# An embedding tower with pairwise products on one core: layers as 32-column strips inside the product units, and four more tables picked for the last tile

## The chip, the cores and the metric

The kernel runs on one NeuronCore of a Trainium2 chip. The metric is the time of one execution on the device in microseconds, the median of several runs. TensorE multiplies, VectorE and ScalarE copy and apply the layers' biases, GpSimd issues the gathers, SyncE most other transfers.

## What is computed

2048 samples each look up 26 embedding rows of 128 numbers in 26 tables (1,000 to 125,000 rows). With one dense row they make 27 features; all 351 pairwise dot products, together with the dense row, go through two layers with ReLU and a last dot product.

```python
e = jnp.stack([tbl_0[ids[:, 0]], ..., tbl_25[ids[:, 25]]], axis=1)
all_emb = jnp.concatenate([r_bottom_output[:, None, :], e], axis=1)      # 2048 x 27 x 128
gram = jnp.einsum('bfd,bgd->bfg', all_emb, all_emb)
z = gram[:, _TRIU_I, _TRIU_J]                                            # 2048 x 351
h = jnp.concatenate([z, r_bottom_output], axis=1)
h = jnp.maximum(h @ W_top1 + b_top1, 0.0)                                # 479 -> 512
h = jnp.maximum(h @ W_top2 + b_top2, 0.0)                                # 512 -> 256
y = h @ W_top3                                                           # 256 -> 1
```

All of it is float32.

## The kernel before

**Tiles and chunks.** The batch is cut into 16 tiles of 128 samples (t = 0 to 15). The layers work on chunks of two tiles (256 columns), c = 0 to 6, and the last two tiles are chunks 7 and 8 of their own (L65).

**Steps.** All work is a list STEPS (L246), written out by hand, which every engine walks in order, doing its own part of each step. Each kind of step:

- *pick(p)* (L575): ten small tables (HOT, L20) are kept on chip, each as a high and a low part. One pick reads the rows of one table for up to four tiles (a block of the table's starts, L21 to L23) with one-hot matmuls: 8 or 10 cuts of 125 table rows, two matmuls each (L588, L589). VectorE makes the one-hots (L432), ScalarE copies the result to hotT (L494). At its end a pick spreads the indices for the pick after next (L561).
- *turn(t, g)* (L597): GpSimd gathers 128 rows of each of four tables (L361); a turn transposes the four (L604) and ScalarE copies them to embT (L502). There are 16 tables in four groups that are always gathered; in tiles 0, 1, 14 and 15 (EXTRA, L35) a fifth group takes four of the ten small tables, which are then not picked for these tiles.
- *stage(t)* (L506, ScalarE only): after the second product unit of tile t - 1, copy the picked rows of tile t from hotT and the dense rows from botT to embT (L518, L520). It waits for botT (L512) and for the products of the tile before.
- *gram(t, u)* (L608), called a product unit here: 64 samples, each a 27 x 27 product of 32 columns of weights, written to one of four strips of 32 partitions (L621). TensorE treats each float32 matmul as two, so the trace shows 128. A unit waits until the last turn is copied and the tile is staged (L616, L617). ScalarE copies unit 0, VectorE unit 1 to gram (L367).
- *hidden1(c, y)*, y = 0 and 1, (L626) and *hidden2(c)* (L647): the layers. Each is eight matmuls of 128 columns of weights and 256 columns of samples, 16 in the trace (L638 and L642, L657). The bias and ReLU are L394 on VectorE and L396 on ScalarE.
- *y(c)* (L662), the result step: eight matmuls of 32 columns of weights, to four strips (L670).

Picks and turns share three PSUM banks (featP, L558), product units, layers and results three others (workP, L569): the step three later of the same kind waits for the copy.

**Order.** In the window of tile t (L204) the turns alternate with picks and layers; the two product units stand at its end, with a pick or a layer between them. hidden1(c, 0) runs one tile after the chunk's last tile, hidden1(c, 1), hidden2(c) and y(c) two tiles after it.

**SyncE** (L333) writes a chunk's products to memory after its last product unit and reads them back, reordered, to zT (L318); after hidden1(c, 1) has ended it loads botT for chunk c + 2 into the same half (L337 to L339).

Of the kernel before, what the change touches and what calls it, by code (L numbers as in the profile page):

```python
# [5 lines left out]
P = 128  # L6
# [5 lines left out]
H1, H2 = 512, 256  # L12
NT = BATCH // P
Q = 4
# [6 lines left out]
ODD_A, ODD_B = [2, 4, 8, 12], [2, 6, 10]  # L21
# [13 lines left out]
EXTRA = {0: 1, 1: 1, 14: 1, 15: 1}  # L35
# [68 lines left out]
def dlrm_tower(nc, bottom, ids, hot_ids, tables, w1, b1, w2, b2, w3, scratch, out):  # L104
# [7 lines left out]
    with ExitStack() as ctx:  # L112
# [75 lines left out]
        def tower_steps(t):  # L188

            steps = []  # L190
            for c, tiles in enumerate(CHUNKS[:LAST - 2]):
                if t == tiles[-1] + 1:
                    steps += [("hidden1", c, 0)]
                if t == tiles[-1] + 2:
                    steps += [("hidden1", c, 1)] + ([("hidden2", c, 0), ("y", c, 0)] if c < LAST - 3 else [])
            return steps
# [6 lines left out]

        def window(t):  # L204

            picks = [x for x in picks_from(t + 1) if t != 1 or x not in picks_from(2)[:2]]
            tower = tower_steps(t)
            late = [x for x in tower if x[0] == "y"]
            tower = [x for x in tower if x[0] != "y"]
            steps = []  # L210
            if t % 2 == 0:
                steps = picks + tower
            else:
                while picks or tower:
                    steps += picks[:1] + tower[:1]
                    picks, tower = picks[1:], tower[1:]
            steps, middle = steps[:-1], steps[-1:]
# [16 lines left out]
        def last_windows():  # L234

            c = LAST - 3
            rows = turns(NT - 2)
            steps = rows[:2] + [("hidden2", c, 0)] + rows[2:] + [("gram", NT - 2, 0), ("y", c, 0), ("gram", NT - 2, 1)]
            rows = turns(NT - 1)
            steps += rows[:3] + [("hidden1", c + 1, 0)] + rows[3:]  # L240
            steps += [("gram", NT - 1, 0), ("hidden1", c + 1, 1), ("gram", NT - 1, 1)]
# [310 lines left out]
        def _(pe):  # L552
# [73 lines left out]
            def hidden1(c, y):  # L626

                step = ("hidden1", c, y)
                n = len(CHUNKS[c]) * P
                half, cols = part(c)  # L630
                wait_work_free(step)
                if y == 0:
                    pe.wait_ge(weights_in, 16 * 5)
                    pe.wait_ge(bottom_in[half], 16 * ((c - (c == LAST)) // 2 + 1))
                for k in range(2):
                    col = slice((2 * y + k) * P, (2 * y + k + 1) * P)
                    acc = workP[:, work_at(step), k * CN:k * CN + n]
                    nc.tensor.matmul(acc, w1_sb[:, 3, col], botT[:, half, cols], start=True, stop=False)  # L638
                    if y == k == 0:
                        pe.wait_ge(z_in[c % 2], 16 * 3 * (c // 2 + 1))  # L640
                    for kt in range(3):
                        last = nc.tensor.matmul(acc, w1_sb[0:K, kt, col], zT[0:K, kt, cols],  # L642
                                                start=False, stop=kt == 2)
                        if k == 1 and kt == 2:
                            last.then_inc(work_full, 1)
# [86 lines left out]
```

## Time and profile before

| | |
|---|---|
| runs | 383.94, 386.55, 390.65 us; median 386.55 |
| span of the profiled execution | 382.8 us |
| TensorE, matmuls | 344.8 us busy, 90% |
| TensorE, weight loads | 296.7 us, 78% |
| VectorE | 225.6 us, 59% |
| ScalarE | 133.2 us, 35% |
| GpSimd | 260.8 us, 68% |
| TensorE clock granted | 0.994 of full speed over the span |

In the profile PE is TensorE's matmuls, PEld its weight loads, which overlap them, DVE VectorE, ACT ScalarE, POOL GpSimd, SPq SyncE's queue. Times are microseconds from the start of the span. The end of a matmul is modelled, so its duration is longer than the distance to the next one; distances between starts are the better measure.

### The profile page before, as it was taken

Reading aid. Unit: us, or ns where it says so; the run is one execution under the profiler, and the core shown is the slowest. Engines: PE = TensorE matmul, PEld = TensorE weight load, DVE = VectorE, ACT = ScalarE, POOL = GpSimd, SP = SyncE. Lnnn points to the kernel's source line nnn. Section 1 sums busy time; section 2 is a strip of 40 time slices with the busy share of each in tenths; the row PEclk is TensorE's granted clock in tenths of the full one; section 3 lists DMA queues with packets and bytes.
Section 4 is the critical chain, followed back from the end, with each engine's and each line's share of the span. In section 5 each row is a group of like instructions: output and inputs, shape, how many; then the busy total and the mean of one; then the engine's idle time right before and its main releaser. Section 6 shows DMA issues by size and latency. Waiting matters only on the chain.

```text
span 382.8 us, 12761 instructions
## 1 busy us (share of the span) xinstructions
PE 344.8 (90%) x5800; PEld 296.7 (78%) x5800; DVE 225.6 (59%) x181; ACT 133.2 (35%) x237; POOL 260.8 (68%) x280
## 2 busy tenths in 40 slices
PE   0677799899999999999999999999999989987975
PEld 0666687678887878878888877889888979876865
DVE  4799399999466655669666383647535705410121
ACT  2762453342251425124152334205252435155000
POOL 6777778777777777777777777777777777770000
PEclk9999899999999999999999999999999999999999
DMA  7966214456222532226322362225322632264130
GB/s 211 240 186 137 56 50 109 130 167 159 61 60 67 129 98 57 63 58 136 92 59 69 77 151 59 62 57 123 107 59 69 134 97 68 54 139 96 34 53 2
DMA packets 44602, 36.71 MB, mean 96 GB/s; under 512 B 33324, under 2 KB 38390, under 8 KB 44548
## 3 DMA queue, kind: packets, MB, share of 16 engines
q1 hardware_dynamic: 34169, 17.79, 19.7%
q0 software_dynamic: 8704, 17.84, 17.8%
q8 instruction: 46, 0.75, 0.8%
q10 hardware_dynamic: 1675, 0.26, 0.4%
q14 instruction: 8, 0.07, 0.1%
HBM read 29.67 MB, written 6.20 MB: 94 GB/s over the span
## 4 chain that ended last, share of the span: by engine, by line
PE 78%; DVE 8%; DMA 5%; issue 4%; ACT 3%; SPq 1%; ACTq 1%; DVEq 0%
PE featP L588 18%; PE featP L589 17%; PE workP L621 14%; PE workP L642 10%; PE workP L657 7%; PE featP L604 7%; DVE onehot L432 5%; PE workP L638 4%; DVE hot_lo L447 3%; PE idsP L561 2%; DMA embT<-table 2%; DMA scratch<-gram 1%; DMA w_sb<-table 1%; DMA zT<-scratch 1%; PE workP L670 1%
## 5 line engine op out<-in xcount | busy, mean ns | idle before, releaser
L361 POOL DMA_INDIRECT rows<-table,idx_all x272 | 259.9, 956 | 84.1 <-issue 81.1
L432 DVE TENSOR_TENSOR onehot<-idsP,rowid 125x1536 fp32r<-125x1536 f32 (+4 forms) x115 | 188.2, 1689 | 26.8 <-PE featP L589 25.8
L588 PE MATMUL featP<-onehot,hot_hi 125*128 125x512 f32 (+2 forms) x406 | 145.1, 366 | 15.3 <-DVE hot_lo L447 7.6
L589 PE MATMUL featP<-onehot,hot_lo 125*128 125x512 f32 (+2 forms) x406 | 140.7, 355 | 0.0
L588 PEld LDWEIGHTS featP<-onehot,hot_hi 125*128 125x128 f32 x406 | 78.4, 193 | 25.9 <-DVE hot_lo L447 7.9
L589 PEld LDWEIGHTS featP<-onehot,hot_lo 125*128 125x128 f32 x406 | 78.5, 193 | 7.5
L621 PEld LDWEIGHTS workP<-embT 128*32 128x32 f32 x4096 | 46.0, 110 | 25.9 <-issue 23.2
L621 PE MATMUL workP<-embT 128*32 128x27 f32 x4096 | 55.6, 196 | 11.3 <-issue 6.0
L494 ACT COPY hotT<-featP 128x512 f32<-128x512 f32 (+3 forms) x49 | 22.7, 473 | 96.5 <-PE featP L589 96.5
L642 PE MATMUL workP<-zT,w_sb 126*128 126x256 f32 (+1 forms) x216 | 47.7, 356 | 0.7 <-DMA zT<-scratch 0.7
L518 ACT COPY embT<-hotT 128x512 f32<-128x512 f32 (+1 forms) x44 | 35.7, 877 | 32.6 <-PE workP L621 25.4
L502 ACT COPY embT<-featP 128x512 f32<-128x512 f32 x68 | 38.2, 595 | 21.7 <-PE featP L604 21.2
L367 DVE COPY gram<-workP 128x432 f32<-128x432 f32 x16 | 9.7, 607 | 59.6 <-PE workP L621 53.4
L642 PEld LDWEIGHTS workP<-zT,w_sb 126*128 126x128 f32 x216 | 37.6, 190 | 5.8 <-DMA zT<-scratch 1.4
L604 PE MATMUL featP<-ident,rows 128*128 128x128 f32 x272 | 38.1, 275 | 0.0
L604 PEld LDWEIGHTS featP<-ident,rows 128*128 128x128 f32 x272 | 31.4, 141 | 4.3 <-issue 0.9
L657 PE MATMUL workP<-h1T,w_sb 128*128 128x256 f32 (+1 forms) x144 | 29.8, 360 | 2.7 <-ACT ysb L367 1.9
L657 PEld LDWEIGHTS workP<-h1T,w_sb 128*128 128x128 f32 x144 | 24.6, 190 | 5.8 <-ACT h1T L396 2.0
L394 DVE TENSOR_SCALAR h1T<-workP,b_sb 128x256 f32<-128x256 f32 (+1 forms) x18 | 7.4, 450 | 36.5 <-PE workP L642 36.5
L394 DVE TENSOR_SCALAR h2T<-workP,b_sb 128x256 f32<-128x256 f32 (+1 forms) x18 | 7.4, 450 | 23.9 <-PE workP L657 23.9
L367 ACT COPY gram<-workP 128x432 f32<-128x432 f32 x16 | 8.3, 520 | 36.8 <-PE workP L621 36.8
L638 PE MATMUL workP<-botT,w_sb 128*128 128x256 f32 (+1 forms) x72 | 20.7, 369 | 0.0
(32 smaller groups left out, 96.8 us busy)
## 6 DMA issues: line engine op xcount, KB each, us to landing
scratch<-gram SPq DMA_DIRECT2D x28, 189.0 KB
rows<-table,idx_all POOLq DMA_INDIRECT x272
zT<-scratch SPq DMA_DIRECT2D x21, 126.0 KB
embT<-table SPq DMA_DIRECT2D x2, 560.0 KB
w_sb<-table SPq DMA_DIRECT2D x2, 560.0 KB
botT<-bottom SPq DMA_DIRECT2D x8, 128.0 KB, 2.4
w_sb<-w SPq DMA_DIRECT2D x1, 1024.0 KB
w_sb<-table SPq DMA_DIRECT2D x2, 448.0 KB
```

The source lines that it names most:

```text
L361: nc.gpsimd.indirect_dma_start(rows[:, slot, m, :], None, tables[(COLD + HOT)[GROUP * g + m]], bass.IndirectOffsetOnAxis(ap=idx_all[:, k, ...
L432: nc.vector.tensor_tensor(onehot[:, j % 3, 0:hi - lo, 0:cols], idsP[0:HP, p % 2, 0:cols].unsqueeze(1).to_broadcast([HP, hi - lo, cols]), r ...
L494: op = nc.scalar.copy(hotT[:, n, at:at + (b - a) * P], featP[:, feat_at(step), a * P:b * P])
L502: nc.scalar.copy(embT[:, :, GROUP * g:GROUP * (g + 1)], featP[:, feat_at(step), :].rearrange("p (f b) -> p b f", f=GROUP)).then_inc(feat_f ...
L518: nc.scalar.copy(embT[:, :, NCOLD + a:NCOLD + b], hotT[:, a:b, at:at + P].rearrange("p f b -> p b f"))
L588: nc.tensor.matmul(acc, hot_hi[n][:, c, :], columns, start=c == 0, stop=False)
L589: last = nc.tensor.matmul(acc, hot_lo[n][:, c, :], columns, start=False, stop=c == CUT[n] - 1)
L604: last = nc.tensor.transpose(featP[:, feat_at(step), m * P:(m + 1) * P], rows[:, k % ROWS_RING, m, :], ident[:])
L621: last = nc.tensor.matmul(workP[32 * q:32 * q + 32, work_at(step), m * NF:(m + 1) * NF], embT[:, b, :], embT[:, b, 0:NF], start=True, stop ...
L638: nc.tensor.matmul(acc, w1_sb[:, 3, col], botT[:, half, cols], start=True, stop=False)
L642: last = nc.tensor.matmul(acc, w1_sb[0:K, kt, col], zT[0:K, kt, cols], start=False, stop=kt == 2)
L657: last = nc.tensor.matmul(acc, w2_sb[:, k, o * P:(o + 1) * P], h1T[:, k, 0:n], start=k == 0, stop=k == H1 // P - 1)
```

## The change

1. Tables 2 and 3 of the list (ODD_B) start their blocks at tiles 2, 5, 8 and 12, not 2, 6 and 10. That makes 46 picks of 44.
2. Tile 15 has no fifth group of gathers. Its four tables are picked, in the block that begins at tile 12.
3. The layers of chunks 0 to 5 are no steps of their own for TensorE. hidden1(c, 0) and hidden1(c, 1) are computed inside the product units 0 and 1 of tile 2c + 3, hidden2(c) in two halves inside the units of tile 2c + 4. Every matmul with 128 columns of weights becomes four with 32 columns each, one per strip. Two blocks (hidden1) or one (a half of hidden2) stand ahead of the unit's own waits, the others between its products, every two or four groups. The later chunks keep the wide form.
4. y(c) moves into the window of tile 2c + 5, behind its second step.
5. In the last tile hidden1(6, 0) and hidden1(6, 1) stand together ahead of its last turn.

The order that comes out, for tiles 8 and 9 (before, then after):

```
y(2) turn pick turn pick turn turn gram(8,0) hidden1(3,0) gram(8,1)
turn pick turn hidden1(3,1) turn turn pick hidden2(3) gram(9,0) pick gram(9,1)

turn pick turn turn turn gram(8,0)+half of hidden2(2) pick gram(8,1)+half of hidden2(2)
turn turn y(2) turn turn hidden1(3,0)+gram(9,0) pick hidden1(3,1)+gram(9,1)
```

```diff
-ODD_A, ODD_B = [2, 4, 8, 12], [2, 6, 10]
+ODD_A, ODD_B = [2, 4, 8, 12], [2, 5, 8, 12]
-EXTRA = {0: 1, 1: 1, 14: 1, 15: 1}
+EXTRA = {0: 1, 1: 1, 14: 1}
...
+        FUSED = {}
+        for c in range(LAST - 2):
+            t = CHUNKS[c][-1] + 2
+            FUSED[("gram", t, 0)] = (("hidden1", c, 0), 0, 8)
+            FUSED[("gram", t, 1)] = (("hidden1", c, 1), 0, 8)
+            FUSED[("gram", t + 1, 0)] = (("hidden2", c, 0), 0, 4)
+            FUSED[("gram", t + 1, 1)] = (("hidden2", c, 0), 4, 8)
+        IN_GRAM = {step for step, _, _ in FUSED.values()}
...
             while len(rows) > 2:
-                mixed += rows[:1] + steps[:1]
-                rows, steps = rows[1:], steps[1:]
-            return mixed + rows + steps + [("gram", t, 0)] + middle + [("gram", t, 1)] + late
+                mixed += rows[:1] + picks[:-1][:1]
+                rows, picks = rows[1:], picks[:-1][1:] + picks[-1:]
+            steps = mixed + rows + picks[:-1] + unit(t, 0) + picks[-1:] + unit(t, 1)
+            y = [("y", CHUNK_OF[t] - 2, 0)] if t % 2 == 1 and CHUNK_OF[t] >= 2 else []
+            return steps[:2] + y + steps[2:]
...
             def gram_unit(t, u):
 
                 step = ("gram", t, u)
+                tower, first, end = FUSED.get(step, (None, 0, 0))
+                ahead = (end - first) // 4
+                if tower:
+                    if first == 0:
+                        wait_tower(tower)
+                    for j in range(first, first + ahead):
+                        tower_strips(tower, j)
                 wait_work_free(step)
...
+                between = {}
+                for j in range(first + ahead, end):
+                    between[(j - first - ahead + 1) * (G // 2) // (end - first - ahead + 1)] = j
                 for m in range(G // 2):
+                    if m in between:
+                        tower_strips(tower, between[m])
                     for q in range(Q):
...
+            def tower_strips(step, j):
+
+                k, i = j // 4, j % 4
+                n = len(CHUNKS[step[1]]) * P
+                for q in range(Q):
+                    strip = slice(32 * q, 32 * q + 32)
+                    weights, moving = operands(step, k, i, strip)
+                    last = nc.tensor.matmul(workP[strip, work_at(step), k * CN:k * CN + n], weights, moving,
+                                            start=i == 0, stop=i == 3)
+                if j == 7:
+                    last.then_inc(work_full, 1)
```

## Rows read from the trace of the kernel before

**Rows 1.** The page: busy time of each engine; shares of the chain.

```profile
PE 344.8 (90%) x5800; PEld 296.7 (78%) x5800; DVE 225.6 (59%) x181; ACT 133.2 (35%) x237; POOL 260.8 (68%) x280
...
PE 78%; DVE 8%; DMA 5%; issue 4%; ACT 3%; SPq 1%; ACTq 1%; DVEq 0%
```

**Rows 2.** Timeline (start, duration, engine, line, operation, count): last gather, last turns.

```profile
344.78 0.95 POOL L361 DMA_INDIRECT rows<-table,idx_all  x1 [0.30 <-issue]
...
351.69 1.04 PE L604 MATMUL featP<-ident,rows 128*128 128x128 f32 x8
```

**Rows 3.** Timeline of the first product unit of tile 4.

```profile
138.51 1.86 PE L621 MATMUL workP<-embT 128*32 128x27 f32 x128 [0.77 <-issue]
138.72 0.94 POOL L361 DMA_INDIRECT rows<-table,idx_all  x1 [0.30 <-issue]
139.35 0.59 PEld L621 LDWEIGHTS workP<-embT 128*32 128x32 f32 x56 [0.15 <-issue]
...
140.13 0.14 PEld L621 LDWEIGHTS workP<-embT 128*32 128x32 f32 x2 [0.18 <-issue]
...
140.30 0.70 PE L638 MATMUL workP<-botT,w_sb 128*128 128x256 f32 x2
```

**Rows 4.** Timeline of the first product unit of tile 15.

```profile
353.79 1.28 PE L621 MATMUL workP<-embT 128*32 128x27 f32 x128 [1.06 <-issue]
355.00 0.70 PE L638 MATMUL workP<-botT,w_sb 128*128 128x256 f32 x2
```

**Rows 5.** Windows of L621 alone: length, PE and PEld busy, clock, DMA share, GB/s.

```profile
139.24:139.34 0.10, 0.05 (x7) 0.00 (x0) 1.00 0.88 266
...
118.60:334.90 216.30, 39.16 (x2816) 31.87 (x2816) 1.00 0.34 85
```

**Rows 6.** Windows of one pick each; PE, PEld, DVE, ACT, POOL busy.

```profile
164.06:169.03 4.97, 4.97 (x26) 3.86 (x22) 2.78 (x2) 0.59 (x2) 3.75 (x5) 1.00 0.20 53
154.78:158.75 3.97, 3.97 (x20) 3.28 (x19) 3.97 (x3) 0.92 (x2) 2.87 (x4) 1.00 0.30 83
298.83:302.53 3.70, 3.70 (x24) 3.70 (x23) 1.96 (x3) 2.80 (x6) 2.79 (x4) 1.00 0.56 112
261.34:264.39 3.05, 3.05 (x20) 3.02 (x19) 3.04 (x3) 2.80 (x6) 2.44 (x3) 1.00 0.53 107
288.01:290.73 2.72, 2.72 (x24) 2.54 (x22) 1.70 (x2) 0.92 (x3) 2.11 (x3) 1.00 0.32 96
```

**Rows 7.** Chain that ended last: hidden2 behind a product unit, and behind a turn.

```profile
120.54 3.65 PE workP L657 x16
...
335.79 3.46 PE workP L657 x16
```

**Rows 8.** Timeline: result steps of 64 and 32 columns, next step of the first.

```profile
125.80 0.45 PE L670 MATMUL workP<-h2T,w_sb 128*32 128x64 f32 x16
126.19 0.66 PE L604 MATMUL featP<-ident,rows 128*128 128x128 f32 x4
...
372.42 0.36 PE L670 MATMUL workP<-h2T,w_sb 128*32 128x32 f32 x16 [0.79 <-DVE h2T L394]
```

**Rows 9.** Timeline of ScalarE: staging of tile 4, copy of its first turn.

```profile
126.07 2.47 ACT L518 COPY embT<-hotT 128x512 f32<-128x512 f32 x3 [4.67 <-PE workP L621]
...
128.77 0.58 ACT L502 COPY embT<-featP 128x512 f32<-128x512 f32 x1
```

**Rows 10.** Timeline of SyncE: load of botT for chunk 2.

```profile
113.15 0.34 SPq L296 DMA_DIRECT2D botT<-bottom  x1
```

**Rows 11.** Line L296, the loads of botT, issue to landing.

```profile
DMA to landing us min/median/max: 2.4/2.4/13.0
```

**Rows 12.** Timeline: end of tile 13's products, zT of chunk 6, end of tile 15's.

```profile
334.70 1.09 PE L604 MATMUL featP<-ident,rows 128*128 128x128 f32 x8
...
348.56 1.56 PE L642 MATMUL workP<-zT,w_sb 126*128 126x256 f32 x6 [0.67 <-DMA zT<-scratch]
...
359.87 1.35 PE L657 MATMUL workP<-h1T,w_sb 128*128 128x256 f32 x5
```

More of the change, by code:

```diff
@@ L184, in dlrm_tower @@
         y_stored = [sem(f"y_stored_{b}") for b in range(2)]
[L188 to L196, printed above, removed]
+        FUSED = {}
[6 more added lines that the diff above has]
+        IN_GRAM = {step for step, _, _ in FUSED.values()}
         def turns(t):
@@ L202, in picks_from, with unit @@
             return [("pick", p, 0) for p in range(NPICK) if PICKS[p][1] == t]
+        def unit(t, u):
+            step = ("gram", t, u)
+            if step not in FUSED:
+                return [step]
+            tower, _, end = FUSED[step]
+            return ([tower] if end == 8 else []) + [step]
         def window(t):
             picks = [x for x in picks_from(t + 1) if t != 1 or x not in picks_from(2)[:2]]
[L207 to L217, printed above, removed]
             rows = turns(t)
@@ L629, in hidden1, with operands @@
+            def operands(step, k, i, out):
+                kind, c, y = step
                 n = len(CHUNKS[c]) * P
                 half, cols = part(c)
[L631 to L645, printed above, removed]
@@ L647, in hidden2 @@
-            def hidden2(c):
-                step = ("hidden2", c, 0)
-                n = len(CHUNKS[c]) * P
-                wait_work_free(step)
-                wait_work_copied(pe, ("hidden1", c, 0))
-                wait_work_copied(pe, ("hidden1", c, 1))
-                for o in range(H2 // P):
-                    acc = workP[:, work_at(step), o * CN:o * CN + n]
-                    for k in range(H1 // P):
-                        last = nc.tensor.matmul(acc, w2_sb[:, k, o * P:(o + 1) * P], h1T[:, k, 0:n],
-                                                start=k == 0, stop=k == H1 // P - 1)
-                        if o == H2 // P - 1 and k == H1 // P - 1:
-                            last.then_inc(work_full, 1)
+                if kind == "hidden2":
+                    return w2_sb[:, i, k * P + out.start:k * P + out.stop], h1T[:, i, 0:n]
@@ new lines, in operands @@
+                at = (2 * y + k) * P
+                if i == 0:
+                    return w1_sb[:, 3, at + out.start:at + out.stop], botT[:, half, cols]
+                return w1_sb[0:K, i - 1, at + out.start:at + out.stop], zT[0:K, i - 1, cols]
+            def tower_strips(step, j):
[8 more added lines that the diff above has]
+                    last.then_inc(work_full, 1)
@@ L662, in result, with tower @@
+            def tower(step):
+                wait_tower(step)
+                for j in range(8):
+                    k, i = j // 4, j % 4
+                    n = len(CHUNKS[step[1]]) * P
+                    weights, moving = operands(step, k, i, slice(0, P))
+                    last = nc.tensor.matmul(workP[:, work_at(step), k * CN:k * CN + n], weights, moving,
+                                            start=i == 0, stop=i == 3)
+                last.then_inc(work_full, 1)
             def result(c):
@@ L684, in _ @@
                     gram_unit(x, y)
-                elif kind == "hidden1":
-                    hidden1(x, y)
-                elif kind == "hidden2":
-                    hidden2(x)
-                else:
+                elif kind == "y":
                     result(x)
+                elif step not in IN_GRAM:
+                    tower(step)
 def kernel(**inputs):
```

21 lines of the change are left out of this document (15 added, 6 removed).

## The prediction

> **What bounds the kernel now.** I read the page's busy times first, then the chain that ended last, then the waits of GpSimd, then stretches of the timeline. TensorE is busy 90% of a span of 382.8 us, and the chain runs through it for 78% of the span [rows 1]. So a microsecond taken from TensorE's queue is a microsecond of time, until another engine is late. The nearest is GpSimd: its gathers follow each other without a wait for anybody, 0.95 us of work and 0.30 of issue, up to 345.7 us [rows 2]. The turn that reads the last group is the second of the pair at 351.69, so it starts at 352.1, 6.4 us behind. Today the gathers do not set the end.
>
> The timeline of a product unit (64 products, which the trace shows as 128 matmuls, each with its weight load) shows where TensorE loses time in its queue. The unit at 138.51 takes 1.79 us to the next step, and its weight loads stop twice, before 139.35 and before 140.13 [rows 3]. The same 128 matmuls at 353.79, when no gather is issued any more, take 1.21 us to the next step at 355.00, with no hole [rows 4]. In 0.10 us of the first hole there is not one weight load [rows 5]; both holes begin within one gather, some 0.4 and 1.15 us behind its start at 138.72 [rows 3]. I read this as instruction supply: it is interrupted for about 0.25 us twice per gather, and a unit that eats 256 instructions in 1.1 us feels it, while a layer of 32 instructions in 3.46 us does not. Busy time over 22 units (tiles 3 to 13) is 39.2 us [rows 5] against 22 x 1.28 = 28.2 at the pace of [rows 4].
>
> **The change, part by part.** The sum is made against the profiled execution, 382.8 us; the median of the runs is 386.55, 3.75 more, which I carry over.
>
> *Picks, +4.4 us.* Tables 0 and 1 of the hot list pick their last block with three tiles, not two; tables 2 and 3 are cut into 3, 3, 4 and 3 tiles, not 4, 4 and 4. A pick costs, in windows that hold exactly one [rows 6]: ten cuts 4.97, 3.70 or 2.72 us for 4, 3 or 2 tiles, eight cuts 3.97 or 3.05 for 4 or 3, and for 2 an estimated 0.8 x 2.72 = 2.18. Table 0 (eight cuts): +0.9. Table 1 (ten): +0.98. Table 2 (eight): 3 x 3.05 + 3.97 - 3 x 3.97 = +1.2. Table 3 (ten): 3 x 3.70 + 4.97 - 3 x 4.97 = +1.2. Together 4.3, and 0.1 for the two further spreads of indices. VectorE makes the two further one-hots beside it, at 59% busy [rows 1]. What it saves, one turn (0.43 us) and four gathers, falls in the tail, below.
>
> *Layers as strips, -2.0 us.* A layer unit is eight blocks of two matmuls at 256 columns: 3.46 us, 0.216 per matmul, and 3.65 where it stands behind a product unit [rows 7]. Nine of the 17 units up to tile 13 pay this 0.2 for the change of width, which goes: -1.8, and some 0.2 more on the way back. Each block becomes eight strip matmuls. The only wide strips of before are those of the result step: 16 of 64 columns take 0.385 us from 125.80 to the next step, with the change of width behind them; busy, 16 of 64 columns show 0.45 and 16 of 32 columns 0.36 [rows 8]. One after the other the first 16 would need 16 x 0.054 = 0.86, so four do run together; four together would give 0.216 and some 0.12 for the change of width. The price of a block is thus 0.432 (four together, no loss) to (0.385 - 0.12) / 0.216 = 1.23 times that, 0.53. I take 0.432: half the columns save 0.09, not half of the time, so the excess is a cost of each small instruction, which 256 columns hide. The upper end would add 136 x 0.10 = 13.6 us.
>
> The Trainium skill (TensorE: Matmul & The Clock Gate, Measured speedup vs the span model) states 2.38 times for three column tiles of 512 columns. An estimate from that page, 3 / 2.38 = 1.26 per block, would add about 15 us. No run here yet shows it at this width.
>
> *Product units, -12.0 us.* Inside a fused unit of tiles 3 to 13 every two or four product groups are followed by a block of 0.43 us with 16 instructions, in which the queue fills again. A hole of 0.25 us should vanish behind it. 22 x (1.79 - 1.21) = 12.8; I keep back 0.8 for the hidden2 units, where four groups (64 instructions in 0.27 us) run between two blocks. Bounds: 0 if the supply is no better, 12.8.
>
> *Waits for ScalarE, +9.8 us.* Here something new is late. Picks and turns use three PSUM banks, so the third of them behind the first turn of a window needs that turn copied out. ScalarE first stages the tile from hotT: from its start at 126.07 to the end of the first turn's copy at 129.35, 3.16 us without the result's copy [rows 9]. So that bank is free 3.35 us after the turn starts. Staging an even tile also waits for botT. The load of it is issued when layer hidden1's second half has ended, at 113.15 for tile 4 [rows 10], and lands 2.4 us later [rows 11]. Before, that half stood in the middle of the window, 13 us ahead of the staging. After, it ends with the last product unit, right in front of it, so the even tiles 4 to 14 get their first bank at 5.6 us instead of 3.35. TensorE reaches the need for it after turn, pick, turn. Tile 4: at 5.6, 0.1 lost. Tile 6: at 4.7, 1.0. Tile 8: 0.15. Tile 10: at 3.8, 1.9. Tile 12: at 4.4, 1.2. Then come the turn copies, 0.59 each, ahead of the products: today a turn straight in front of a product unit leaves 0.77 us idle and 0.08 of modelled end, 0.85 (tiles 4, 8, 12, [rows 3]); one block ahead covers half. That leaves 0.4 (tile 6), 0.75 (8), 0.45 (10) and 0.85 (12), where the copies are late too; tile 2, with neither pick nor block, 0.85; tile 3, 0.3. In tiles 5 and 9 the window is turn, turn, result, turn, with no pick: the fourth turn waits from 1.9 to 3.4, and its copy delays the products by 0.7: 2.2 each. Sum 12.35, less 3 x 0.85 of today, 9.8.
>
> *Result steps, +1.2 us.* Before, they followed a product unit, at one width; now five stand between turns or picks and pay the change of width, some 0.25 each [rows 7].
>
> *Tail, -0.1 us.* From the end of tile 13's products to the end of tile 15's, before: 334.70 to 359.87 [rows 12]. After: five turns, of which the fourth waits for the bank to 4.9 us, the products with hidden2 in them to 12.4, two turns, result, turn to 14.3. There hidden1 of chunk 6 waits for zT, which lands 13.9 us behind the products (348.56, [rows 12]). Two halves to 21.5, one turn, the wait for its copy, 22.9, two units of 1.1: 25.1 against 25.2. The wait for zT covers botT's here. Behind 359.87 stand the write of the last products and the last layers, whose steps are the same. The last group is gathered 5 us earlier, but TensorE reads it no earlier: nothing.
>
> Sum: 4.4 - 2.0 - 12.0 + 9.8 + 1.2 - 0.1 = +1.3 us, span 384.1, median 387.9 us.
>
> **The rivals.**
> *The supply does not recover* (slower): the interruptions reach the fused units as they reach the bare ones, since one whole unit now has 384 instructions. For it: the longest holes are longer than a block. Against: bare layers show none. It decides once under half of the 12 us come back. 387.9 + 12 = 400 us.
> *Strips lose when side by side* (slower): 0.53 per block, +13.6 us, 401.5 us. For it: the result step [rows 8]. Against: its dependence on columns is weak. By the Trainium skill's figure above it would be about 403 us.
> *Products go faster than 1.21* (faster): with a full queue behind each block only streaming counts, 128 x 0.216 x 27 / 256 / 4 = 0.73 us, a further 22 x 0.48 = 10.6: 377.3 us. Against: the units at 353.79 had a microsecond of idle time to fill the queue [rows 4] and still took 1.21.
> *The gathers set the end*: four fewer give -5 us, 382.9. Against: the 6.4 us [rows 2].
>
> **How the numbers follow.** Forecast 0.60; supply 0.12; strips 0.12; fast products 0.12; gathers 0.04. A kernel like this can be told from no change at about 2%, 378.8 to 394.3 us. Faster: most of the fast products and a low tail of the forecast (stalls of ScalarE covered, -5): 0.15. Slower: both slow rivals and a little of the forecast: 0.25. Same: 0.60. Range 377 to 401: from the fast products to the strips at 0.53, cutting about half of either outer case. The forecast's own is 380 to 394.
>
> **What would show it.** Strips: from one block's first matmul to the next 0.43 us, no wait. Supply: a fused hidden1 unit lasts 4.6 to 4.7 us and no weight-load hole is left in it. ScalarE: staging of even tiles starts 2.3 us later and waits for botT, and TensorE shows 1.9 us of idle time in tile 10 and 1.5 in tiles 5 and 9. Picks: TensorE 4 us more on L588 and L589. GpSimd ends at 341. It would be wrong if hidden1 units last over 5.2 us, or if the idle time in front of picks and turns stays below 3 us in all.

## The result, and the profile after

The changed kernel takes 403.59 us in the median of 4 runs (402.58 to 406.94), the kernel before 386.69 beside it. The ratio is 1.049 with an interval of 1.043 to 1.054. The forecast was 387.9 us with a range of 377 to 401, so the time lies outside the range. (Medians below are over all runs of a kernel; the ratios, each against the runs of the kernel before beside it, leave out runs in a slower state, which is why one ratio under 1 stands beside a median above the one of before, and why the trace of a_shift64, which is of such a run, is not used.)

The two profiled executions differ by 19.6 us, the medians by 16.9. How long TensorE ran at half clock differs from execution to execution of one kernel: the profiled one of the changed kernel was granted 0.975 of the clock, which is 20.5 us at half clock, the other three 0.983 to 0.987, which is 10 to 14 us, and they took 402.6 to 406.9 us. So what is put down to half clock below holds for the traced execution.

The page of the changed kernel: span, busy times, granted clock in 40 slices, the queue that fetches instructions (packets, MB), shares of the chain.

```profile
span 402.4 us, 14580 instructions
...
PE 351.0 (87%) x6698; PEld 294.7 (73%) x6698; DVE 230.3 (57%) x186; ACT 133.2 (33%) x245; POOL 257.6 (64%) x276
...
PEclk9999899899999999999999998999999999969899
...
q8 instruction: 53, 0.87, 0.9%
...
PE 73%; DVE 7%; ACT 7%; DMA 6%; issue 6%; SPq 1%; DVEq 0%; ACTq 0%
```

Against [rows 1], TensorE is busy 6 us longer in a span 19.6 us longer, and "issue" and ScalarE each have a larger share of the chain. Of what TensorE waited for, first before and then after (us in total, times, longest):

```profile
PE workP L621 <- issue: 6.0, 9, 1.1
```

```profile
PE workP L631 <- issue: 12.8, 15, 2.1
PE featP L602 <- ACT embT L500: 7.0, 4, 3.0
```

The first of these is the surprise: product units in which nothing is waited for, and TensorE stands still all the same, up to 2.1 us at a time. I split the span by the kind of step that TensorE was in, from the first matmul of a step to the first of the next, summed over all steps of the two traces:

| steps | before | after | difference | forecast |
|---|---|---|---|---|
| picks (44, then 46) | 173.4 | 181.0 | +7.6 | +4.4 |
| turns (68, then 67), with the waits in and behind them | 41.1 | 52.2 | +11.1 | about +9.8 |
| products, hidden1, hidden2 | 149.8 | 150.6 | +0.8 | -14.0 |
| result steps (9) | 3.8 | 3.3 | -0.5 | +1.2 |
| ahead of the first step | | | +0.6 | 0 |

The forecast column puts the waits for ScalarE with the turns, where most of them show, and leaves out the tail's -0.1. Most of the miss is in the third row: 14.8 of the 18 us.

A fused unit that runs undisturbed is as forecast. These are windows of the changed kernel (length, then busy time of PE, PEld, DVE, ACT, POOL, the granted clock, DMA): a unit with half of hidden1 in it, and two of the stretches at half clock.

```profile
206.70:211.35 4.65, 4.65 (x193) 3.51 (x192) 2.48 (x2) 0.58 (x2) 3.68 (x4) 1.00 0.21 60
...
245.90:249.30 3.40, 3.40 (x80) 1.93 (x76) 0.00 (x0) 0.38 (x1) 2.49 (x4) 0.50 0.23 57
...
379.00:382.40 3.40, 3.40 (x8) 2.73 (x9) 0.61 (x1) 0.00 (x0) 0.00 (x0) 0.50 0.25 32
```

4.65 us is 3.46 of layer and 1.19 of products: four strips side by side cost what one wide matmul costs, and no short hole is left. Seven of the twelve hidden1 units take 4.65 to 4.66. The undisturbed hidden2 halves take 2.96 to 3.13. But not all are undisturbed. Here are the weight loads of tile 15's two product units:

```profile
374.16 1.45 PEld L631 LDWEIGHTS workP<-embT 128*32 128x32 f32 x136 [0.93 <-issue]
377.77 1.11 PEld L631 LDWEIGHTS workP<-embT 128*32 128x32 f32 x120 [2.17 <-issue]
```

No gather runs any more at 375, and no semaphore is waited for. What does run, besides small packets of SyncE's queue and one of 0.01 MB of q14, is one packet of q8, a queue that brings instructions. Its row in the DMA view of 375.1 to 376.5 us:

```profile
q8 instruction: 1, 0.02, 5.6%
```

The packets are 16 KB (0.87 MB in 53), and TensorE's instructions, its waits counted, are 13566 = 53.0 x 256; before they were 11760 = 45.9 x 256, for 46 packets:

```profile
q8 instruction: 46, 0.75, 0.8%
```

So a packet is a block of 256 of TensorE's instructions. I counted them in order of time, from 0. Every hole of over 0.45 us in a product unit, in both traces, stands in front of the instruction whose number is 193 more than a multiple of 256, that is at one and the same place of a block, and 1.24 to 1.61 us behind the end of a packet. The packet starts mostly 0.1 to 1.8 us behind the previous boundary and takes 0.9 to 1.4. Together some 3.4 us: where TensorE needed less for its 256 instructions and the packet came only then, it stood still until the block was there. Not every fast block is waited for: before, the boundaries at 120.79 and 261.21 stand only 2.06 and 2.15 us behind the ones ahead of them and cost under 0.2 us, because their packets had started 2.89 and 0.54 us ahead of those. A bare layer half has 32 instructions in 3.46 us, a product unit 256 in 1.2, a fused hidden1 unit 384 in 4.65, a fused hidden2 half 320 in 3.0. (Two of the expectations below count the last one too high.)

The Trainium skill (Runtime: NRT & Kernel Launch, Instruction fetch mechanics) states blocks of 16 KiB, 256 instructions, fetched over a DMA queue of the sequencer's own while the previous one is executed, and that the cost of a boundary is mostly hidden. The trace agrees on the size of the block; on the cost it differs, 2.07 us at this one boundary.

The chain of the changed kernel (start, length, what it goes through) shows the wait for botT ahead of tile 14's products, the hole in those products, and the hole of tile 15:

```profile
347.97 2.28 DMA botT<-bottom
350.31 1.44 ACT embT L516 x2
...
361.29 1.81 issue
...
375.70 2.07 issue
```

### The profile page after: what moved, and what is told of

Read it like the earlier page. It is cut to its first block, busy times and chain, and to the rows that moved or that the text cites. A ratio compares the mean times of both kernels' runs of the same rounds, so it can differ in the third digit from the quotient of the medians.

```text
span 402.4 us, 14580 instructions
## 1 busy us (share of the span) xinstructions
PE 351.0 (87%) x6698; PEld 294.7 (73%) x6698; DVE 230.3 (57%) x186; ACT 133.2 (33%) x245; POOL 257.6 (64%) x276
## 4 chain that ended last, share of the span: by engine, by line
PE 73%; DVE 7%; ACT 7%; DMA 6%; issue 6%; SPq 1%; DVEq 0%; ACTq 0%
PE workP L668 17%; PE featP L586 17%; PE featP L587 16%; PE workP L631 11%; PE workP L680 6%; PE featP L602 5%; DVE onehot L430 5%; ACT embT L516 4%; DMA botT<-bottom 2%; DMA embT<-table 2%; DVE hot_lo L445 2%; PE idsP L559 2%; DMA w_sb<-table 1%; ACT embT L500 1%; ACT embT L518 1%
## 5 line engine op out<-in xcount | busy, mean ns | idle before, releaser
L586 PE MATMUL featP<-onehot,hot_hi 125*128 125x384 f32 (+2 forms) x424 | 152.2, 366 | 16.4 <-DVE hot_lo L445 6.0
L587 PE MATMUL featP<-onehot,hot_lo 125*128 125x384 f32 (+2 forms) x424 | 147.3, 354 | 0.0
L631 PEld LDWEIGHTS workP<-embT 128*32 128x32 f32 x4096 | 71.9, 113 | 39.1 <-issue 24.7
L631 PE MATMUL workP<-embT 128*32 128x27 f32 x4096 | 69.2, 195 | 15.8 <-issue 12.8
L492 ACT COPY hotT<-featP 128x256 f32<-128x256 f32 (+3 forms) x57 | 23.8, 437 | 98.6 <-PE featP L587 98.6
L668 PE MATMUL workP<-zT,w_sb 126*32 126x256 f32 x576 | 43.9, 392 | 0.0
L602 PEld LDWEIGHTS featP<-ident,rows 128*128 128x128 f32 x268 | 30.9, 143 | 11.1 <-ACT embT L500 8.0
L668 PE MATMUL workP<-h1T,w_sb 128*32 128x256 f32 x384 | 34.0, 403 | 0.0
L559 PE MATMUL idsP<-hot_idf,identR 128*128 128x512 f32 (+2 forms) x46 | 16.7, 368 | 6.3 <-DVE hot_idf L418 6.3
L668 PEld LDWEIGHTS workP<-zT,w_sb 126*32 126x32 f32 x576 | 15.1, 112 | 2.1
L668 PE MATMUL workP<-botT,w_sb 128*32 128x256 f32 x192 | 15.3, 389 | 0.0
```

The lines of the kernel that those rows point to most:

```text
L492: op = nc.scalar.copy(hotT[:, n, at:at + (b - a) * P], featP[:, feat_at(step), a * P:b * P])
L559: nc.tensor.matmul(idsP[:, p % 2, 0:cols], identR[:, p:p + 1].to_broadcast([P, P]), hot_idf[:, 0:cols], start=True, stop=True).then_inc(sp ...
L586: nc.tensor.matmul(acc, hot_hi[n][:, c, :], columns, start=c == 0, stop=False)
L587: last = nc.tensor.matmul(acc, hot_lo[n][:, c, :], columns, start=False, stop=c == CUT[n] - 1)
L602: last = nc.tensor.transpose(featP[:, feat_at(step), m * P:(m + 1) * P], rows[:, k % ROWS_RING, m, :], ident[:])
L631: last = nc.tensor.matmul(workP[32 * q:32 * q + 32, work_at(step), m * NF:(m + 1) * NF], embT[:, b, :], embT[:, b, 0:NF], start=True, stop ...
```

## The experiments

All kernels in one table. "Idle at boundaries" is the sum over a kernel's trace of TensorE's idle times of over 0.2 us in front of an instruction of number 256 n + 193 that came within 1.75 us of the end of a fetch; "half clock" is the time within the span at which 0.5 of the clock was granted. "Rest" is the span less the first and less half of the second, so an estimate of what would be left if neither existed (at half clock a step takes at most twice as long, so half of that time is the most that it can cost, and the rest is a lower bound).

| kernel | median us | ratio to before | span | idle at boundaries | half clock | rest |
|---|---|---|---|---|---|---|
| before | 386.69 | | 382.8 | 1.6 | 4.3 | 379.0 |
| changed | 403.59 | 1.049 (1.043-1.054) | 402.4 | 10.8 | 20.5 | 381.4 |
| b_shift64 | 394.20 | 1.021 (1.013-1.030) | 390.7 | 6.3 | 11.3 | 378.8 |
| b_shift32 | 385.31 | 0.997 (0.993-1.002) | 385.9 | 5.1 | 10.2 | 375.7 |
| before_picks | 399.32 | 1.032 (1.024-1.041) | 400.2 | 6.2 | 20.9 | 383.7 |
| picks_shift64 | 399.73 | 1.037 (1.028-1.045) | 396.4 | 8.2 | 10.2 | 383.1 |
| b_strips | 397.36 | 1.030 (1.020-1.039) | 394.9 | 9.7 | 17.1 | 376.7 |
| strips_shift64 | 391.94 | 1.019 (1.009-1.030) | 389.5 | 7.3 | 7.5 | 378.5 |
| b_nogather | 373.26 | 0.965 (0.957-0.974) | 369.9 | 5.5 | 3.4 | 362.7 |
| shift128 | 397.44 | 1.034 (1.024-1.045) | 394.8 | 8.7 | 6.8 | 382.7 |
| a_shift64 | 401.48 | 1.036 (1.026-1.047) | | | | |
| wide | 398.61 | 1.032 (1.021-1.043) | 397.4 | 7.2 | 6.8 | 386.8 |
| bot3 | 396.91 | 1.029 (1.019-1.038) | 395.0 | 11.8 | 13.7 | 376.4 |
| unpick | 392.28 | 1.020 (1.010-1.029) | 390.6 | 11.0 | 10.2 | 374.4 |
| a_tail | 403.73 | 1.042 (1.034-1.051) | 402.6 | 8.1 | 20.5 | 384.2 |
| combo | 388.98 | 1.005 (0.999-1.010) | 387.5 | 8.5 | 6.9 | 375.6 |
| combo_tail | 388.69 | 0.995 (0.988-1.001) | 384.5 | 7.1 | 6.8 | 373.9 |
| mended | 385.13 | 0.995 (0.990-0.999) | 385.2 | 8.6 | 17.1 | 368.1 |

### Does the place of the code matter?

*shift128* puts 128 satisfied waits (the trace shows 64 instructions) at the start of TensorE's queue in the changed kernel:

```diff
             for p in range(2):
                 spread_ids(p)
+            for _ in range(128):
+                pe.wait_ge(ident_ready, 1)
```

> The changed kernel with 128 further waits in TensorE's queue, all on a semaphore that is long reached, in the idle time ahead of its first pick; nothing else differs. Theory A (instruction fetch): the long holes in product units (0.57 to 2.26 us, nine of them, 12.2 us in all) stand where TensorE's queue crosses from one fetched block of 256 instructions into the next, at instruction 256 j + 448. With 128 more instructions in front, every crossing falls 128 instructions earlier in the program, so the holes move to other units or vanish, their places in the program are 256 j + 320, and the time moves by some microseconds, 394 to 408 us. Theory B (the holes belong to the order of the work, the strips or the waits): they stay in the same units, and the time is 403.6 within 1 us.

It measured 397.44 us, 6 less than the changed kernel. All seven holes of over 0.45 us in product units stand again at number 193 of a block, and so some of them at other steps: tile 9's first unit now has one (1.02 us, ended at 247.99), the first units of tiles 6 and 12 (183.45 and 318.17 in the changed kernel) have none. That the holes sit at boundaries of the instruction stream, and not at some product unit, is shown.

*b_shift64* and *b_shift32* do the same to the kernel before, with 64 and 32 waits.

> The kernel before with 64 waits that are long satisfied put at the start of TensorE's queue, which moves all later instructions against the blocks of 256 that are fetched. Nothing else differs. Theory A: long holes in the product units stand where the 256 instructions behind the last block boundary ran in under 3.4 us, always at the same place in a block, and so in other units than before (near 145, 231, 335, 350 and 366 us of the span by an estimate from the trace of before, 10 us in sum where the same estimate gives 6.5 for before itself and the trace shows 2.2): 388 to 394 us. Rival B (the place of the code does not matter): 386 us within 1, with the holes at 235 and 344 us as before.

> The kernel before with 32 satisfied waits at the start of TensorE's queue, half of those of the shifted one before it. Theory A (before itself lies at a lucky place, 1.6 us of idle time at block boundaries where seven other kernels show 6 to 12): idle time at the boundaries 3 to 8 us and one to three more stretches at half clock: 388 to 394 us. Rival B (a shift costs time only by chance of that one place, and most places are as good as before's): 386 us within 1.5.

64 waits that do nothing cost 8.4 us (394.2 against 385.8). Holes came at three of the five places expected (231, 350 and 366). Another, of 0.47 us, ended at 338.13, in the last pick. Two of them in the timeline:

```profile
231.82 0.67 PE L638 MATMUL workP<-botT,w_sb 128*128 128x256 f32 x2 [2.23 <-issue]
...
353.47 1.01 PE L621 MATMUL workP<-embT 128*32 128x27 f32 x75 [2.28 <-issue]
```

32 waits cost nothing: 385.31, where 388 to 394 was expected. Its boundaries show 5.1 us of idle time, as expected, but the rest is 3.3 us shorter, and I have no reason for that. So of three places of the same kernel two are equal and one is 8 us slower; the view that the kernel before lies at one lucky place fell.

### Each part alone

*b_strips* issues each layer matmul as four strips of 32 columns where it stood before; *strips_shift64* adds 64 waits.

```diff
-                    nc.tensor.matmul(acc, w1_sb[:, 3, col], botT[:, half, cols], start=True, stop=False)
...
+                    for kt in (3, 0, 1, 2):
...
+                        for q in range(Q):
```

> The kernel before with one part of the change alone: every layer matmul of 128 output columns is issued as four strips of 32, at its old place between the steps; picks, order and product units are those of before. Theory A (long holes come from the fetch of instruction blocks, strips run side by side at no loss): a bare layer half stays at 3.4 to 3.5 us, the 2 us for the change of width come off, the short holes in the bare product units stay, and the fetch holes grow only where a layer and a product unit share a block of 256 instructions, from 2.2 us in sum to 3 to 8: 385 to 391 us. Rival B (strips lose when side by side, 0.53 us a block): all 27 layer units lose 0.8 us each, about 20 us: 405 us.

> The kernel before with every layer matmul as four strips at its old place, as in the run b_strips (397.4 us), and 64 satisfied waits at the start of TensorE's queue. Theory A (strips cost idle time at boundaries, since layers now bring 128 instructions and not 32 to each 3.5 us, and the amount depends on the place): idle time at boundaries 4 to 10 us, 388 to 397 us. Rival B (strips themselves are slower in sum): 397 to 399 us with the layer units over 3.6 us each.

Measured 397.36 and 391.94, so 5.4 us of it is place. An undisturbed layer step of 256 columns takes 3.45 to 3.60 us, before 3.46 to 3.66. Strips as such lose nothing; the rest of b_strips is 2.3 us under before's and that of strips_shift64 0.5, where the forecast had -2.0. What they add is idle time at boundaries, 9.7 and 7.3 us against 1.6, since 128 instructions, not 32, now come with each layer.

*before_picks* has only the new cuts and gathers; *picks_shift64* adds 64 waits.

```diff
-ODD_A, ODD_B = [2, 4, 8, 12], [2, 6, 10]
+ODD_A, ODD_B = [2, 4, 8, 12], [2, 5, 8, 12]
...
-EXTRA = {0: 1, 1: 1, 14: 1, 15: 1}
+EXTRA = {0: 1, 1: 1, 14: 1}
```

> The kernel before with the other part of the change alone: the four tables of the hot list pick the last tile and are cut into other blocks, and tile 15 gathers four fewer. The forecast's term is +4.4 us for the picks and about -0.4 for one turn less: 390 us. Theory A adds that the instructions behind the changed picks lie elsewhere in the fetched blocks, which may add or take up to 3 us: 387 to 394. Rival B (the picks were under-priced, as undoing them in the changed kernel gave back 11 us): 396 us or more, with the picks' own time up by more than 8 us over the 44 or 46 picks.

> The kernel before with the picks of the changed one, as in the run before_picks (399.3 us), and 64 satisfied waits at the start of TensorE's queue. Theory A (9 of its 13.5 us were place: 4.6 us of idle time at boundaries and five stretches at half clock): with other boundaries it falls to 388 to 395 us. Rival B (the picks themselves cost 13 us): 399 us within 2.

Both missed what theory A expected: 399.32 and 399.73 us, and the shift changes nothing. Yet the picks' own steps are only 5.2 and 6.1 us longer, not over 8. The rest of the 13 us is knock-on. In before_picks, hidden1 is 7.0 us longer, 5.7 of it in one place:

```profile
322.49 2.08 PE L642 MATMUL workP<-zT,w_sb 126*128 126x256 f32 x4 [2.81 <-DMA zT<-scratch]
```

```profile
321.40:328.20 6.80, 5.71 (x14) 4.55 (x14) 0.00 (x0) 0.00 (x0) 4.88 (x6) 0.50 0.24 65
```

The zT of chunk 5 comes too late for its hidden1. TensorE waits for it from 319.7 to 322.5, and its clock falls to half at 321.4, within the wait, for 6.8 us. In picks_shift64 that wait is small, but the tail has holes of 2.39 and 2.79 us. Shown: the picks cost 5 to 6 us themselves. The remaining 7 to 8 were spent at both places of the code, with different causes in each; that they always are is not shown.

*unpick* is the changed kernel with the diff above reversed.

> The changed kernel with the picks and the gathers of before (tables 2 and 3 in blocks 2, 6, 10; a fifth group of gathers in tile 15). My working: picks -4.4 us, one turn more in the tail +0.5. Theory A: 399.5 us, the time is TensorE's sum. Theory B: the early picks of tables 2 and 3 had been bound by VectorE and by table loads, so their 2.2 us did not come back, and undoing gives -6.6 + 0.5, 397.5 us. The phase of the instruction blocks shifts with it, by up to some 3 us either way.

392.28 us: 11.3 us come back, more than either theory said; 5.4 of them in the picks' steps (181.0 to 175.6), the rest in turns (-2.9), fused units (-2.5, with +1.5 in the bare ones) and hidden2 of chunk 6, which no longer runs at half clock (-1.7).

### Where the short holes come from

*b_nogather* gathers only into the ten buffers once, with the waits for gathers changed to suit, so that most tiles are computed from rows that are not their own:

```diff
-            for k, (t, g) in enumerate(GATHERS):
+            for k, (t, g) in enumerate(GATHERS[:ROWS_RING]):
```

> The kernel before with the gathers left out but for the first ten, one for each buffer; the turns read what lies in the buffers, so the numbers of most tiles are not computed from their own rows. TensorE's queue is the same. Theory A (the short holes in product units come from the gathers' descriptors, the long ones from the fetch of instruction blocks and its place): a bare product unit goes from 1.79 to 1.21 us, 32 units 17 us less in sum, some of it given back as fetch holes, since 256 instructions then run in 1.2 us and not 1.8: 368 to 375 us. Rival B (the short holes are TensorE's own): 384 to 386 us, with the holes of 0.25 us as before.

373.26 us, as theory A had it. The first product unit of tile 4 has no hole left and takes 1.21 us to the next step, against 1.79 in [rows 3]:

```profile
134.55 1.28 PE L618 MATMUL workP<-embT 128*32 128x27 f32 x128 [0.77 <-issue]
135.76 0.70 PE L635 MATMUL workP<-botT,w_sb 128*128 128x256 f32 x2
```

The 32 product units fell from 57.8 to 47.1 us in sum. The short holes come from the gathers. By which way a gather holds TensorE up is not shown: the kernel leaves out GpSimd's work, the descriptors and the transfers all at once. The long holes do not come from them: four units still take 2.1 to 3.6 us, and boundaries show 5.5 us.

### Strips or wide matmuls in the changed kernel

*wide* keeps the changed order and puts each layer in whole matmuls ahead of the products of its unit.

```diff
-                    for j in range(first, first + ahead):
-                        tower_strips(tower, j)
+                    tower_wide(tower, first, end)
+                    tower, first, end, ahead = None, 0, 0, 0
```

> The changed kernel, same places and same order, but every fused layer is computed in the wide form, 128 columns of weights, whole ahead of the unit's products: 32 instructions per layer unit, not 128. Theory A (strips bring too many instructions for the fetch): the long holes fall to the two or three of the kernel before, -9 us, but the short holes of the products return, 22 to 24 units at +0.5 us, and each unit pays a change of width of 0.2: +16 us. Sum 403.6 + 7, about 410 us. Theory B (strips are cheap and nothing else): the same +16 without the -9, about 419 us.

398.61 us, 5 less than the changed kernel, where both theories had more. A hidden1 unit takes 5.31 us, from its first matmul here to the pick at 213.40, with the short holes back in it:

```profile
208.09 0.59 PE L679 MATMUL workP<-botT,w_sb 128*128 128x256 f32 x2
...
211.64 1.83 PE L631 MATMUL workP<-embT 128*32 128x27 f32 x128
213.40 0.50 PE L586 MATMUL featP<-onehot,hot_hi 125*128 125x512 f32 x1
```

With strips it is 4.65, and a hidden2 half 3.05 against 3.58. At those rates strips between products would win 12 x 0.66 + 12 x 0.53 = 14 us over the 24 units, as much as the forecast had for both its terms. The 24 units of the two traces are only 1.5 us apart (107.5 and 109.0 us), and with strips the kernel ends 5 us later. Three things take the win back. The strips are 1728 further instructions, and boundaries show 10.8 us of idle time against 7.2. Half clock is 20.5 us against 6.8, at most 6.8 us of time. These two are 10.4 us, not 14. The third is a side effect of the edit: hidden1 stands whole ahead of its unit's products, so it ends earlier, botT's load goes out earlier, and the turns are 4.3 us shorter in *wide* (47.9 against 52.2; tile 6's second turn takes 0.35 us and not 1.31). So the 5 us are not the price of the instructions alone.

### The wait for botT

*bot3* gives botT a third buffer and issues each load a chunk earlier.

```diff
-        botT = sb("botT", [P, 2, CN])
+        botT = sb("botT", [P, 3, CN])
...
-                elif kind == "hidden1" and y == 1 and x + 2 < LAST:
+                elif kind == "hidden1" and y == 1 and x + 3 < LAST:
```

> The changed kernel with three buffers for botT, so that a chunk's load is issued a chunk earlier. The staging of even tiles no longer waits for it. My working put these waits at 4.9 us up to tile 13 and covered at tile 14. Theory A: the first turn of even tiles is copied 2.3 us sooner, tiles 6, 10 and 12 lose 1.0, 1.9 and 1.2 us less, and the clock stays whole at tile 14 where TensorE now idles 3.2 us: 403.6 - 5 - 2 = 396 to 398 us. Theory B (the time is set by the instruction fetch, which takes back what is gained): over 401 us.

396.91 us, 6.7 less. The changed kernel's wait list has the row below, one for each even tile from 4 to 14; in bot3's list there is none, and the turns are 44.7 us in sum and no more 52.2.

```profile
ACT embT L516 <- DMA botT<-bottom: 38.8, 6, 6.6
```

### The tail, and a mended kernel

*a_tail* puts the second half of hidden1 of chunk 6 back between the product units of tile 15.

```diff
-            steps += [("hidden1", c + 1, 0), ("hidden1", c + 1, 1)] + rows[3:]
-            steps += [("gram", NT - 1, 0), ("gram", NT - 1, 1)]
+            steps += [("hidden1", c + 1, 0)] + rows[3:]
+            steps += [("gram", NT - 1, 0), ("hidden1", c + 1, 1), ("gram", NT - 1, 1)]
```

> The changed kernel with one step back at its old place: the second half of hidden1 of chunk 6 stands between the two product units of tile 15 and not ahead of both. Theory A (a boundary of 256 instructions costs time when the 256 before it run in under 3.4 us): the hole of 2.07 us at 375.7 goes, since 3.5 us of layer now lie in its block, and with it the stretch at half clock behind it (1.7 us at most): 3 to 4 us less, 399.6 to 400.6. Rival B (the holes are bound to the product units of tile 15 or to the end of the gathers): the hole stays in the second unit, 403.6.

The hole went as expected, and so did the half clock behind it: the weight loads of both units run through, and hidden2 takes 3.56 us where it took 5.24.

```profile
374.00 1.30 PEld L631 LDWEIGHTS workP<-embT 128*32 128x32 f32 x128 [1.22 <-issue]
...
378.99 1.18 PEld L631 LDWEIGHTS workP<-embT 128*32 128x32 f32 x128 [0.33 <-issue]
```

From the first turn of tile 14 to the end it is 51.0 us and no more 54.4. But the time is 403.73, as before the edit: the stretch up to tile 14, whose instructions are the same, took 3.6 us longer. At 97.9 it has a boundary with 1.96 us of idle time, where the changed kernel has none, because the fetch started 4.5 us behind the previous boundary and not at it. So a boundary's cost is not settled by the instructions alone. What delays a fetch stays open.

*combo* (bot3, unpick, hidden2 wide), *combo_tail* (that and a_tail) and *mended* (bot3, unpick and a_tail, all strips kept):

> The changed kernel with three things undone or added: the picks and gathers of before, a third botT buffer whose load is issued a chunk earlier, and the layers hidden2 as whole matmuls of 128 columns ahead of the products of their unit, with hidden1 still in strips between the products. Theory A: from the changed kernel's 403.6, the picks give back 5.4, the third buffer 7.5 (its waits before turns), and the hidden2 units, now with 32 instructions of layer and not 128, lose most of their fetch holes (12 us in sum) against 0.5 us each for the short holes and the change of width, net 5: 384 to 389 us. Rival B (the fused places themselves cost more than strips and buffers): over 392 us.

> The kernel called combo (picks and gathers of before, third botT buffer, hidden2 in whole matmuls ahead of its products) with the same step moved back between the product units of tile 15. Theory A: the hole of 2.15 us at 363 goes, and nothing ahead of it moves: combo less 2.2 to 3.5, so 385 to 387, level with the kernel before. Rival B: as combo, 389.

> The changed kernel with 64 satisfied waits at the start of TensorE's queue. Theory A (the dense fused units meet a boundary wherever it lies): idle time at boundaries stays at 8 to 12 us, and the time at 396 to 404 us, between the 128-wait version and the unshifted one. Rival B (the loss is mostly a bad place): idle time at boundaries under 6 us and under 394 us.

> The changed kernel with strips at all its places, but the picks and gathers of before, a third botT buffer, and the second half of hidden1 of chunk 6 back between the product units of tile 15. Theory A: from the changed kernel's 403.6, less 5.4 (picks), 7.5 (waits for botT) and 3.4 (the hole and the half clock in the tail): 387 us, within 3. Rival B (the fused hidden2 units, with 384 instructions in 3.0 us, hold it above): 391 us or more, with over 10 us of idle time at boundaries.

They measured 388.98, 388.69 and 385.13. The losses found add up: undone one by one, the picks and the wait for botT gave back 11.3 and 6.7 us and the tail nothing; undone together, 18.5. The mended kernel is level with the kernel before (0.990 to 0.999), not a gain worth its instructions. Its boundaries still show 8.6 us. a_shift64, the changed kernel at a third place, measured 401.48.

## Why the prediction was wrong

**What bounds the kernel.** Right: TensorE. GpSimd's gathers ended at 342.8 and set nothing.

**Picks, +4.4.** Under-sized. The steps of picks are 7.6 us longer, 5.2 and 6.1 with the picks changed alone. The largest single part stands in the window of tile 1: a pick there of eight cuts and three tiles took 4.65 us, not the 3.05 of [rows 6]. It waits for nothing once it has begun; behind the 2.12 us of waiting ahead of it the clock falls to half at 71.8, and the distance from one matmul to the next goes from 0.17 to 0.32 us:

```profile
71.33 0.33 PE L587 MATMUL featP<-onehot,hot_lo 125*128 125x384 f32 x1
71.50 0.33 PE L586 MATMUL featP<-onehot,hot_hi 125*128 125x384 f32 x1
...
72.21 0.53 PE L587 MATMUL featP<-onehot,hot_lo 125*128 125x384 f32 x1
72.53 0.53 PE L586 MATMUL featP<-onehot,hot_hi 125*128 125x384 f32 x1
```

The same pick takes 3.22 us in before_picks and 3.24 in *wide*, where the clock stayed whole. The forecast also priced picks only by their own time, while their move changes which wait of the next windows is late; alone, that cost more than as much again.

**Layers as strips, -2.0.** Right. A block costs 0.43 us in the fused unit (4.65 less 1.2 over eight), so four strips lose nothing. By an estimate from the Trainium skill's 2.38 times for three strips (TensorE: Matmul & The Clock Gate, Measured speedup vs the span model) a unit would be 0.9 us longer, 8 x 0.11; the undisturbed units here do not show it (4.65 us, four strips).

**Product units, -12.0.** This is the step that failed: "A hole of 0.25 us should vanish behind it. 22 x (1.79 - 1.21) = 12.8". The short holes did vanish, and b_nogather shows that they belong to the gathers; that a gather interrupts the supply of instructions stays a reading. (The second hole of [rows 3] begins at 139.95, 0.3 us behind the end of the gather and not within it.) But I asked of "instruction supply" only how it is interrupted, not how it works, and put what the strips' own instructions cost it at nothing. Instructions come in blocks, and a block that was used up in under some 3.4 us was mostly waited for. Before, 1.6 us stood there in all, in three holes in product units (ended at 81.50, 235.36 and 345.28) that I had passed over; after, 10.8, of which 0.35 stands in a turn. By the sum: 8.8 us of idle time more in this row, and 4.9 more of half clock in three steps (6.28 for 4.65 at 245.36, 4.67 for 3.05 at 354.44, 5.24 for 3.56 at 378.92), together 13.7 of the row's miss of 14.8. The prediction's own sign of being wrong, hidden1 units of over 5.2 us, came in three of the twelve (5.23, 5.57 and 6.28), from boundaries and half clock and from no cause that it named.

**Waits for ScalarE, +9.8.** Right in mechanism and nearly in size. That the turns' +11.1 us stands so near is partly luck: up to tile 13, which the term is about, they are 8.6 us longer, and the other 2.5 belong to the tail. By the length of the step against the one before, tile 10 lost 1.76 (forecast 1.9), tile 6 0.96 (1.0), tile 12 1.06 (1.2); the third turns of tiles 5 and 9 lost 1.60 and 2.10 (1.5). Two of these waits in the trace, tile 9's turn and the pick in tile 10:

```profile
244.77 0.66 PE L602 MATMUL featP<-ident,rows 128*128 128x128 f32 x4 [1.89 <-ACT embT L500]
...
265.89 0.44 PE L586 MATMUL featP<-onehot,hot_hi 125*128 125x384 f32 x1 [1.51 <-ACT embT L500]
```

What I did not see is what a wait costs beside its length: behind the 1.89 us TensorE had half the clock from 245.9 to 249.3, another 1.6 us. In the whole span half clock went from 4.3 to 20.5 us.

**Result steps, +1.2.** Wrong in sign, -0.5: they take 0.38 us between turns too. The change of width that I charged does not show.

**Tail, -0.1.** It failed: from the end of tile 13's products to that of tile 15's, 30.9 us instead of 25.2 ([rows 12]). The wait for botT came there too (3.1 us in front of the fourth turn, the chain above), where I had written that zT covers it; zT was not late at all. Two holes, of 1.8 and 2.1 us, come on top.

**The rivals.** The two that came near in size had the wrong mechanism. "Strips lose when side by side" (401.5 us, 0.12) wants 0.53 us for a block, and the undisturbed units show 0.43. "The supply does not recover" (400 us, 0.12) wants the short interruptions in the fused units, and 4.65 us leaves no room for them; the supply did fail there, but at the boundaries of blocks. No rival was about the number of instructions, though the change adds 15% to TensorE's, and none about the clock.

**How much belongs to the change.** Over three places each, the kernel before measured 386.7, 394.2 and 385.3, the changed one 403.6, 397.4 and 401.5; the means are 388.7 and 400.8. So the change costs some 12 us on average over these places, and a shift of either kernel moves it by up to 9. An estimate from the rests (377.8 on average before, 382.8 for changed, shift128 and a_tail) makes some 5 us of that plain time, and the other 7 are boundaries and half clock. The forecast has 1.3 us of the 5, the picks alone were under-sized by 0.8 to 1.7, and the wait for botT in the tail is 3.1.

## What to carry to other kernels

Count the instructions of TensorE, waits and weight loads included, per stretch, and set each 256 against the 3.4 us that a block of them mostly took to arrive here: splitting a matmul into strips was free on the array and was paid in the queue. Put long matmuls between stretches of short ones, as the kernel before did in tile 15. And before a few per cent are put down to an edit, shift the code with some waits that do nothing and measure again.

## What the hardware showed that was not expected

- TensorE's instructions came in blocks of 256. A block that was executed faster than its successor was fetched left TensorE idle for up to 3 us (3.02 at 350.2 in b_strips), until 1.22 to 1.65 us beyond the end of the fetch.
- Gathers (0.95 us on GpSimd, one in 1.25) went with dense product units of 1.79 us; without gathers they took 1.21.
- TensorE fell to half clock behind 1.9 us without work at 242.9, and behind 2.1 at 375.7, with busy work on both sides. It did not behind 2.28 us at 353.5 in b_shift64, nor behind 2.23 at 246.7 in *wide*: whether a wait of this length costs more than itself differed from place to place.
- 64 waits on a semaphore long set, 3.4 us of TensorE's start that nobody missed, changed the time by 8.4 us.
